# One-hot columns with 113 low values and two digits of the high part; a penalty table; a pick by one maximum

## The chip, the cores and the metric

The kernel runs on one core of a Trainium2 chip. The metric is device time in microseconds (us) of one execution. The program holds four graph layers in one launch; nothing is computed on the host.

## The reference, cut to what matters

There are 6250 nodes with 64 features and 206250 edges sorted by destination. Five times (the four rounds of the first layer and once in the second) a number per node must be brought to every edge by the edge's source:

```
# first layer, four rounds (Wa = att_W, W = conv_W)
logit = (x[src] @ W.T + b) @ Wa[:, :64].T + (x[dst] @ W.T + b) @ Wa[:, 64:].T
a = exp(leaky_relu(logit, 0.2));  n = segment_sum(a, dst);  h = relu(x / where(n == 0, 1, n))
x = rmsnorm(h + x);  x = rmsnorm(x + relu(x @ hW.T + hb))
# second layer
e = (x @ head_w)[src] + (x @ tail_w)[dst] + rel_w[edge_type]
a = softmax of e over the edges of each dst;  out = segment_sum(a * x[src], dst)
# third and fourth layer: segment_sum(x[src], dst) with weights and relu, twice; segment_sum(w * x[src], dst)
```

Both sums split into one scalar per node: p for the source side and q for the destination side. Reading p[src] for all edges is called a pick here. After each layer x is added and normalised.

## The kernel before, in words

An edge list of 128 x 1620 slots lies with 1620 consecutive edges on each partition; column t holds the 128 edges with offset t. Node numbers are split as node = 128 * high + low, with 49 high values.

**Setup.** Each column of source numbers is turned on its side: the low 7 bits (`lowF`) are transposed on PE (L754), cast by ACT (L606) and stored as 1620 rows of 128 bytes in `low_rows` (L394). For one chunk of `CH` = 30 columns, SP loads the chunk's row of 3840 bytes into all 128 partitions of `bcast[:, h]` (a partition broadcast, L399 and L405), DVE compares it with the partition's number (`columns`, L1032), which gives a one-hot matrix in fp8 per column, and SP stores it to `onehots` (L404). There are 54 chunks and two buffers h. SP waits for `oh_made` before it stores a chunk and reloads its `bcast` half; DVE waits for `bc_loaded[h]` and `oh_saved[h]`. All of DVE's later setup stands behind this loop: the starts of the nodes' edge ranges (L1045 to L1067), the edge types (L1082), the one-hot of the high part `oha` for all columns (27 instructions, L1097), then `x_ready` (L1102), for which PE waits to begin the first layer.

**A pick** (five times). PE computes p and q for all nodes (`scalars`, L802: 49 blocks of 128 nodes). DVE splits p into three bf16 pieces (`table`, 128 low values by 49 high values) and hands q to POOL (`spread`). POOL scatters the q of each node to its first edge by 49 indirect DMAs (`scatter_heads`, L558). Meanwhile PE takes the stored one-hot columns, a chunk at a time from two buffers `ohb[:, h]` that SP refills (`pick_loads`, L449, after `pick_psum`): 30 columns with three matmuls each (L815) put, for every edge, the 49 values of p with the edge's low part into PSUM. DVE multiplies these with `oha` (L1166) and sums over the 49 (L1171). PE may write a PSUM half again after `pick_read`, DVE's multiplication. The first two chunks of each pick stand outside the loop. Then come two scans over the edges, the exponential, and `gather_ends` on POOL.

After the picks follow the edge sums with windows (turn, L907 to L1318) and the dense blocks (L928), which the change doesn't touch.

All order is written out by hand: each engine's program is a list in its block, and semaphores tie them. SP issues its DMAs in order.

Of the kernel before, what the change touches and what calls it, by code (L numbers as in the profile page):

```python
# [42 lines left out]
CH = 30  # L43
NCH = TF // CH
PB = 10
# [4 lines left out]
GR = 4  # L50
NQ = 13
# [37 lines left out]
assert 2 * HEAVY + 2 * LIGHT + 1 == NDB and HEAVY + 2 * LIGHT + 1 == TT // (NQ * GR)  # L89
assert NRB * P == E // KC + N and TT % RING == 0 and TF % CH == 0 and NR * TR == TT and TF % TC == 0 and NCH % 2 == 0  # L90
# [12 lines left out]
def gnn(nc, x_in, src, dst, etype, eweight, conv_W, conv_b, att_W, conv_nw, conv_nb, hid_W, hid_b, hid_nw, hid_nb,  # L103
        head_w, head_b, tail_w, tail_b, rel_w, W1_root, W1_rel, b1, W2_root, W2_rel, b2, out):
    with ExitStack() as ctx:
# [14 lines left out]
        low_rows = dram("low_rows", (TF, P), U8)  # L120
# [3 lines left out]
        rowptr_d = dram("rowptr_d", (NP + 16,))  # L124
# [14 lines left out]
        arena = sb("arena", [P, 19845])  # L139
        X = sb("X", [P, NB, F])  # L140
        V = sb("V", [P, NB, F])
        xT = sb("xT", [P, NP])
# [11 lines left out]
        pqs = sb("pqs", [P, NB, 2])  # L154
        table = sb("table", [P, 3, NB], BF16)
        rest = sb("rest", [P, 2, NB])
        spread = sb("spread", [P, NB])
# [46 lines left out]
        lowF = view(2 * TF, TF)  # L204
# [8 lines left out]
        assert at <= 19845  # L213
        oha = arena[:, :].bitcast(U8)[:, 0:TF * NB].rearrange("p (t a) -> p t a", a=NB)
# [6 lines left out]
        assert at <= 19845  # L221
# [5 lines left out]
        assert at <= 19845  # L227
# [9 lines left out]
        ohb = share(0, 1920, U8).rearrange("p (h e) -> p h e", h=2)  # L237
        bcast = share(1920, 1920, U8).rearrange("p (h e) -> p h e", h=2)
        picked = share(3840, 2 * CH * NB).rearrange("p (h t a) -> p h t a", h=2, a=NB)
# [16 lines left out]
        xT8 = xT[:, :].bitcast(U8)  # L256
        xT16 = xT[:, :].bitcast(U16)
# [49 lines left out]
        square_me = sem("square_me"); squared = sem("squared"); next_ready = sem("next_ready"); next_loaded = sem("next_loaded"); half_ready = sem("half_ready"); counted = sem("counted"); pe_ok = sem("pe_ok"); sp_ok = sem("sp_ok"); masked = sem("masked")  # L307
        out_stored = sem("out_stored"); link_done = sem("link_done"); pick_sum = sem("pick_sum")
# [14 lines left out]
        ENDS_PER = 16 * NB  # L323
        NLOAD = 29
        block = ctx.enter_context(nc.Block())
# [8 lines left out]
        def _(sp):  # L334
# [61 lines left out]
            sp.wait_ge(low_stored, 16 * (TF // TC))  # L396
            lows = low_rows.rearrange("(c t) e -> c (t e)", t=CH)
            for h in range(2):
                sp.dma_start(bcast[:, h, :], lows[h, :].partition_broadcast(P)).then_inc(bc_loaded[h], 16)  # L399
# [19 lines left out]
            sp.dma_start(rowptr_d[0:NP].rearrange("(j p) -> j p", p=P), picked[0:NB, 0, :, :].rearrange("j a b -> j (a b)")[:, 0:P]).then_inc(rp_stored, 16)  # L419
            sp.dma_start(rowptr_d[NP:NP + 1].unsqueeze(0), ones_row[0:1, 0:1]).then_inc(rp_stored, 16)  # L420
            sp.wait_ge(rp_stored, 32)
            sp.dma_start(picked[0:NB, 1, :, :].rearrange("j a b -> j (a b)")[:, 0:P], rowptr_d[1:NP + 1].rearrange("(j p) -> j p", p=P)).then_inc(rp_loaded, 16)
# [112 lines left out]
        def _(pool):  # L535
# [8 lines left out]
                           allow_small_or_imprecise_dtypes=True).then_inc(consts, 1)  # L544

# [55 lines left out]
        def _(act):  # L601

            act.wait_ge(memz, 3)
            for c in range(TF // TC):
                act.wait_ge(low_psum, c + 1)
                nc.scalar.copy(VF[0:TC, c * P // 4:(c + 1) * P // 4].bitcast(U8), tb[c % 2][0:TC, 0:P]).then_inc(low_copied, 1)  # L606
# [129 lines left out]
        def _(pe):  # L736
# [14 lines left out]
            for c in range(TF // TC):  # L751
                if c >= 2:
                    pe.wait_ge(low_copied, c - 1)
                nc.tensor.transpose(tb[c % 2][0:TC, 0:P], lowF[:, c * TC:(c + 1) * TC], ident[:, :]).then_inc(low_psum, 1)  # L754
# [4 lines left out]
            for a in range(3):  # L759
# [20 lines left out]
            pe.wait_ge(rp_loaded, 16)  # L780
            nc.tensor.transpose(tb[1][:, 0:NB], picked[0:NB, 1, :, :].rearrange("j a b -> j (a b)")[:, 0:P],
                                ident[0:NB, 0:NB]).then_inc(en_psum, 1)
            pe.wait_ge(last_ready, 1)
# [22 lines left out]
            def pick(k):  # L806
# [176 lines left out]
        def _(dve):  # L983
# [11 lines left out]
            nc.vector.memset(X[:, NB - 1, :], 0.0).then_inc(memz, 1)  # L995
            nc.vector.memset(prevc[:, :], -1).then_inc(memz, 1)
# [6 lines left out]
            link(nc.vector.tensor_scalar(junk.bitcast(I32), srcFi, 127, None, ALU.bitwise_and))  # L1003
            nc.vector.tensor_copy(lowF, junk.bitcast(I32)).then_inc(low_ready, 1)
# [3 lines left out]

            link(nc.vector.tensor_copy(zF, dstFi))
            nc.vector.tensor_copy(lo8, lowF).then_inc(enc_ready, 1)  # L1010
# [13 lines left out]

            dve.wait_ge(tile_row, 48)
# [5 lines left out]
            def columns(h):  # L1031
                nc.vector.tensor_scalar(ohb[:, h, :], bcast[:, h, :], iota_col[:, 0:1], ONE_FP8, ALU.is_equal,  # L1032
                                        ALU.mult).then_inc(oh_made, 1)

            for h in range(2):
                dve.wait_ge(bc_loaded[h], 16)
                columns(h)
            with dve.Fori(1, NCH // 2) as i:
                for h in range(2):
                    dve.wait_ge(bc_loaded[h], i * 16 + 16)  # L1040
# [21 lines left out]
            nc.vector.tensor_copy(starts[:, :], small[:, 2, :]).then_inc(rp_ready, 1)  # L1062
            dve.wait_ge(rp_psum, 1)
            nc.vector.tensor_copy(picked[0:NB, 0, :, :].rearrange("j a b -> j (a b)")[:, 0:P], tb[0][0:NB, 0:P]).then_inc(rp_copied, 1)
            dve.wait_ge(en_psum, 1)
# [25 lines left out]
            dve.wait_ge(oh_made, NCH)  # L1091
            link(nc.vector.memset(xT[F:F + 1, :], 1.0))

            dve.wait_ge(tile_saved, 80)
            dve.wait_ge(w_copied, 4)
            for t in range(0, TF, 2 * CH):
                nc.vector.tensor_tensor(oha[:, t:t + 2 * CH, :], peF[:, t:t + 2 * CH].unsqueeze(2).to_broadcast([P, 2 * CH, NB]),  # L1097
# [346 lines left out]
```

## Time and profile before

| what | value |
|---|---|
| median of 3 runs | 9668.47 us (9647.0 to 9670.61) |
| the profiled execution: its own time / its span | 9664.09 us / 9662.3 us |
| DVE busy | 4775.4 us (49%) |
| PE busy / weight loads | 3862.4 us (40%) / 3295.0 us (34%) |
| POOL busy | 3805.5 us (39%) |
| ACT busy | 1439.2 us (15%) |
| pick: matmuls L815 | 24300, 719.4 us busy |
| pick: DVE product L1166 / sum L1171 | 270 each, 453.5 us / 454.7 us busy |

No engine is busy for half of the span, so the busy shares say little: the program is a row of stages, and each has to be read by itself. The stages that the change touches are setup (0 to 511 us) and the five picks (about 259 us each, at 541, 991, 1437, 1886 and 2367 us). "Remote" and "another core or an unknown queue" in a one-core program mark a wait whose releaser the profile couldn't name.

### The profile page before, as it was taken

The page shows a single profiled execution, that of the slowest core. Times are in us where ns is not written, and L with a number is a line of the kernel's source. Part 1 is how long each engine was busy: PE and PEld are TensorE (multiplying, and loading weights), DVE is VectorE, ACT ScalarE, POOL GpSimd, SP SyncE. Part 2 cuts the span into 40 slices and gives each one's busy share as a digit, 9 for nine tenths or more (in the row PEclk, how much of TensorE's full clock was granted, in tenths as well). Part 3 has the DMA queues.
Part 4 walks back from the last instruction along what each step waited for, and adds up shares of the span by engine and source line. Part 5 has one row for each costly group of instructions (what it writes and reads, how often), then busy time and mean ns, then how long its engine had stood idle before and what let it go on. Part 6 is the DMA issues. An engine that isn't in the chain of part 4 may idle for free.

```text
span 9662.3 us, 177202 instructions
## 1 busy us (share of the span) xinstructions
PE 3862.4 (40%) x64404; PEld 3295.0 (34%) x64404; DVE 4775.4 (49%) x9543; ACT 1439.2 (15%) x3656; POOL 3805.5 (39%) x3797
## 2 busy tenths in 40 slices
PE   0053535252334443333333333999623222222223
PEld 0043535252323332222222223889522222222222
DVE  4556547383457765555555556434333333333334
ACT  4000010101012221111111111646200000000000
POOL 0112121303325555555555553000155556555554
PEclk9986868585765555555555555989755555555555
DMA  6321213030221111111111111534211111111111
GB/s 206 100 68 50 86 31 110 8 111 17 81 66 43 49 40 35 31 37 30 37 31 31 37 30 34 166 116 167 76 20 20 20 20 21 20 21 20 21 20 21
DMA packets 266130, 519.12 MB, mean 54 GB/s; under 512 B 120301, under 2 KB 132255, under 8 KB 265681
## 3 DMA queue, kind: packets, MB, share of 16 engines
q1 hardware_dynamic: 144525, 403.62, 12.8%
q0 software_dynamic: 121216, 111.75, 6.0%
q14 instruction: 320, 2.62, 0.1%
q8 instruction: 69, 1.13, 0.0%
HBM read 413.23 MB, written 105.99 MB: 54 GB/s over the span
## 4 chain that ended last, share of the span: by engine, by line
issue 25%; DVE 23%; PE 15%; another core or an unknown queue 15%; DVEq 15%; DMA 1%; ACT 1%; POOL 1%; SPq 0%; ACTq 0%; POOLq 0%
DVEq L1304 9%; PE psum L928 7%; DVE arena L1318 6%; PE psum L907 5%; DVE U L1166 4%; DVE arena L1298 4%; DVE U L1312 3%; DVE U L1310 3%; DVEq L1318 2%; PE psum L846 1%; DVEq L1319 1%; PE psum L848 1%; PE psum L937 1%; DVEq L1296 1%
## 5 line engine op out<-in xcount | busy, mean ns | idle before, releaser
L588 POOL DMA_INDIRECT arena<-x_d,stage x3224 | 3241.4, 1005 | 3753.5 <-ACT stage L664 2539.9
L907 PE MATMUL psum<-arena 128*65 128x128 f32 (+1 forms) x6448 | 1597.0, 421 | 2235.2 <-DVE arena L1298 1574.6
L1318 DVE TENSOR_TENSOR arena<-psum,arena 65x128 f32 (+1 forms) x3224 | 916.5, 284 | 2400.3 <-issue 871.6
L907 PEld LDWEIGHTS psum<-arena 128*65 128x65 f32 (+1 forms) x6448 | 1242.6, 221 | 2454.7 <-DVE arena L1298 1670.1
L915 PE MATMUL psum<-U 64*128 64x49 bf16 x9472 | 419.5, 215 | 1674.2 <-DVE U L1312 1329.5
L1298 DVE TENSOR_SCALAR arena<-iota_row,edges 128x128 f32<-128x128 f32 x3224 | 901.8, 355 | 334.8 <-issue 240.1
L815 PE MATMUL psum<-table,U 128*128 128x49 bf16 x24300 | 719.4, 186 | 650.6 <-issue 383.4
L915 PEld LDWEIGHTS psum<-U 64*128 64x128 bf16 x9472 | 334.5, 114 | 1868.8 <-DVE U L1312 1495.3
L1310 DVE TENSOR_TENSOR U<-U,iota_bf 128x1024 bf16<-128x1024 bf16 x592 | 724.4, 1224 | 384.9 <-issue 378.2
L815 PEld LDWEIGHTS psum<-table,U 128*128 128x128 fp8e4 x24300 | 675.3, 96 | 694.5 <-issue 684.4
L676 ACT CAST xT<-psum 128x784 uint8<-128x784 f32 x592 | 478.9, 812 | 2566.2 <-remote 1326.2
L928 PE MATMUL psum<-U,arena 128*128 128x64 bf16 x21756 | 665.0, 193 | 31.2 <-DVE arena L1361 23.5
L1166 DVE TENSOR_TENSOR U<-psum,arena 128x1470 f32<-128x1470 f32 x270 | 453.5, 1679 | 445.1 <-remote 355.6
L928 PEld LDWEIGHTS psum<-U,arena 128*128 128x128 bf16 x21756 | 646.8, 98 | 57.2 <-issue 57.1
L566 POOL DMA_INDIRECT gath<-scans_d,ends x196 | 206.1, 1051 | 975.5 <-DMA scans_d<-flats 917.0
L664 ACT COPY stage<-cont 128x4 int32 (+1 forms) x806 | 157.4, 195 | 2472.1 <-remote 1262.7
L558 POOL DMA_INDIRECT heads_d<-spread,starts x245 | 234.8, 958 | 650.8 <-DVE spread L1154 577.6
L1171 DVE TENSOR_REDUCE flats<-U 128x1470 f32 x270 | 454.7, 1684 | 61.2 <-DVE U L1166 60.9
L707 ACT CAST arena<-arena 128x3200 bf16<-128x3200 uint8 x148 | 422.9, 2859 | 285.5 <-PE psum L928 280.5
L1361 DVE CAST arena<-arena 128x3072 bf16<-128x3072 uint8 x148 | 260.5, 1760 | 388.3 <-PE psum L928 388.2
L795 PE MATMUL psum<-ident,X 128*64 128x128 f32 x539 | 97.6, 341 | 591.9 <-DVE X L1135 391.0
L1312 DVE TENSOR_TENSOR U<-flats,iota_bf 128x392 bf16<-128x392 bf16 x592 | 331.5, 560 | 0.5 <-issue 0.3
(245 smaller groups left out, 2416.0 us busy)
## 6 DMA issues: line engine op xcount, KB each, us to landing
U<-onehots SPq DMA_DIRECT2D x270, 480.0 KB, 3.3
arena<-adj_d SPq DMA_DIRECT2D x148, 784.0 KB, 4.3
adj_d<-xT SPq DMA_DIRECT2D x37, 1568.0 KB
arena<-x_d,stage POOLq DMA_INDIRECT x3224
U<-low_rows SPq DMA_DIRECT2D x54, 480.0 KB, 4.5
onehots<-U SPq DMA_DIRECT2D x54, 480.0 KB, 2.7
x_d<-X SPq DMA_DIRECT2D x3, 1568.0 KB, 9.1
flats<-heads_d SPq DMA_DIRECT2D x5, 810.0 KB, 4.9
```

Source lines behind the costliest of these rows:

```text
L588: nc.gpsimd.indirect_dma_start(out=rowbuf[:, h * GR + j, 0:F], out_offset=None, in_=x_d[u], in_offset=bass.IndirectOffsetOnAxis(ap=stage[: ...
L676: nc.scalar.copy(adj[:, half, :, :, k * UC:(k + 1) * UC], psum[:, 2 * (k % 2):2 * (k % 2) + 2, 0:UC * NB].rearrange("p w (s a) -> p w a s" ...
L815: mm = nc.tensor.matmul(pb[h * NBK + b][:, t * NB:(t + 1) * NB], ohb[:, h, c:c + P].bitcast(FP8), table[:, r, :], start=(r == 0), stop=(r ...
L907: nc.tensor.matmul(psum[0:M, sum_bank(h), j * WIN:(j + 1) * WIN], rowbuf[:, h * GR + j, 0:M], onewin[:, (h % WR) * GR + j, :], start=True, ...
L915: mm = nc.tensor.matmul(psum[:, 2 * (k % 2) + w, c * NB:(c + 1) * NB], ohlo[KC * w:KC * w + KC, k % OHR, c, :], ohhi[KC * w:KC * w + KC, k ...
L928: mm = nc.tensor.matmul(pb[r % 2][:, 0:F], adjb[:, r % 2, a * P:(a + 1) * P], pieces[:, k, a * F:(a + 1) * F], start=(a == 0 and k == 0), ...
L1166: nc.vector.tensor_tensor(picked[:, h, :, :].rearrange("p (b t) a -> p b t a", t=PB), banks, oha[:, bass.ds(t, CH), :].rearrange("p (b t) ...
L1298: ins = nc.vector.tensor_scalar(onewin[:, ((h + 1) % WR) * GR + j, :], iota_row[:, :], edges[:, 0, h + 1, j:j + 1], edges[:, 1, h + 1, j:j ...
L1304: bases = nc.values_load_multi_w_load_instructions(g_base[0:1, bass.ds(tile, GR)], engines=[mybir.EngineType.DVE], min_val=0, max_val=N - ...
L1310: nc.vector.tensor_tensor(ohlo[:, k % OHR, :, :], loT[:, col].unsqueeze(2).to_broadcast([P, UC, P]), iota_bf[:, :].unsqueeze(1).to_broadca ...
L1312: nc.vector.tensor_tensor(ohhi[:, k % OHR, :, :], hiT[:, col].unsqueeze(2).to_broadcast([P, UC, NB]), iota_bf[:, 0:NB].unsqueeze(1).to_bro ...
L1318: nc.vector.tensor_tensor(win, psum[0:M, sum_bank(h), j * WIN:(j + 1) * WIN], win, ALU.add).then_inc(added, 1)
```

## The change

A node number is now split as node = 113 * high + low, and high (0 to 55) as 8 * first + second. Of the 128 rows of a one-hot column, 113 stand for low, 7 for the first digit and 8 for the second. The table has a row for each: a low row holds p for the 56 high values; a digit row holds -2^126 in every column whose own digit is another, and 0 elsewhere. The matmul thus gives p in the one column that fits and something very negative in the other 55, and a pick is one maximum over 56. `oha`, its 27 instructions, and the product L1166 are gone. A chunk has 27 columns (60 chunks). DVE works the digits out of the source number; they are stored as three planes (`digit_rows`), and `bcast` is loaded in three DMAs, of 113, 7 and 8 partitions. p and q are computed for 56 blocks of 113 nodes, and the scatter has 56 indirect DMAs of 113 rows.

```diff
-CH = 30
+CH = 27
-PB = 10
+PB = 9
+LO = 113
+H1 = 7
+H2 = 8
+HI = H1 * H2
+BELOW = -2.0 ** 126
@@ SP: the planes and the broadcast loads
-            for c in range(TF // TC):
-                sp.wait_ge(low_copied, c + 1)
-                sp.dma_start(low_rows[c * TC:c * TC + TC, :], VF[0:TC, c * P // 4:(c + 1) * P // 4].bitcast(U8)).then_inc(low_stored, 16)
+            for k in range(3):
+                sp.wait_ge(digits_ready, k + 1)
+                sp.dma_start(digit_rows[k].rearrange("(c t) e -> t c e", t=TC),
+                             digits8[0:TC, k, :].rearrange("t (c e) -> t c e", e=P)).then_inc(low_stored, 16)
+            parts_of = [(0, LO), (LO, LO + H1), (LO + H1, P)]
+            def digits_in(h, chunk):
+                for k, (lo, hi) in enumerate(parts_of):
+                    sp.dma_start(bcast[lo:hi, h, :], rows_of[k][chunk, :].rearrange("a e -> (a e)").partition_broadcast(hi - lo)).then_inc(bc_loaded[h], 16)
...
-                    sp.dma_start(bcast[:, h, :], lows[bass.ds(i * 2 + h, 1), :].rearrange("a e -> (a e)").partition_broadcast(P)).then_inc(bc_loaded[h], 16)
+                    digits_in(h, bass.ds(i * 2 + h, 1))
@@ POOL
-                for j in range(NB):
-                    nc.gpsimd.indirect_dma_start(out=heads_d, out_offset=bass.IndirectOffsetOnAxis(ap=starts[:, j:j + 1], axis=0),
-                                                 in_=spread[:, j:j + 1], in_offset=None).then_inc(heads_done, 16)
+                for j in range(HI):
+                    nc.gpsimd.indirect_dma_start(out=heads_d, out_offset=bass.IndirectOffsetOnAxis(ap=heads_at[0:LO, j:j + 1], axis=0),
+                                                 in_=spread[0:LO, j:j + 1], in_offset=None).then_inc(heads_done, 16)
@@ PE
-                for j in range(NB):
-                    mm = nc.tensor.matmul(pb[0][:, 2 * j:2 * j + 2], xT[0:F + 1, j * P:(j + 1) * P], uv[:, k, :],
+                for j in range(HI):
+                    mm = nc.tensor.matmul(pb[0][:, 2 * j:2 * j + 2], xT[0:F + 1, j * LO:j * LO + P], uv[:, k, :],
@@ DVE: 13 instructions of 108x1920 for the digits and 10 small ones are new; then
-                nc.vector.tensor_scalar(ohb[:, h, :], bcast[:, h, :], iota_col[:, 0:1], ONE_FP8, ALU.is_equal,
+                nc.vector.tensor_scalar(ohb[:, h, :], bcast[:, h, :], digit[:, 0:1], ONE_FP8, ALU.is_equal,
-            for t in range(0, TF, 2 * CH):
-                nc.vector.tensor_tensor(oha[:, t:t + 2 * CH, :], peF[:, t:t + 2 * CH].unsqueeze(2).to_broadcast([P, 2 * CH, NB]),
-                                        iota_row[:, 0:NB].unsqueeze(1).to_broadcast([P, 2 * CH, NB]), ALU.is_equal).then_inc(masked, 1)
-                link(nc.vector.tensor_copy(table[:, 0, :], pqs[:, :, 0]))
+                link(nc.vector.scalar_tensor_tensor(rest[:, 2, :], pqs[:, :, 0], is_lo[:, 0:1], other[:, 2, :], ALU.mult, ALU.add))
+                link(nc.vector.tensor_copy(table[:, 0, :], rest[:, 2, :]))
-                        nc.vector.tensor_tensor(picked[:, h, :, :].rearrange("p (b t) a -> p b t a", t=PB), banks,
-                                                oha[:, bass.ds(t, CH), :].rearrange("p (b t) a -> p b t a", t=PB),
-                                                ALU.mult).then_inc(pick_read, 1)
-                        nc.vector.tensor_reduce(peF[:, bass.ds(t, CH)], picked[:, h, :, :], AX, ALU.add).then_inc(pick_sum, 1)
+                        nc.vector.tensor_reduce(peF[:, bass.ds(t, CH)].rearrange("p (b t) -> p b t", t=PB), banks, AX,
+                                                ALU.max).then_inc(pick_read, 1)
```

SP's order in the loop that builds the one-hot columns, before (U<-low_rows is the broadcast load of `bcast`, onehots<-U the store):

```order
L404 ISA [waits oh_made]
L404 DMA onehots<-U 128x3840
L405 REGISTER_ALU
L405 DMA U<-low_rows 128x3840
L404 REGISTER_ALU [waits oh_made]
L404 DMA onehots<-U 128x3840
L405 ISA
L405 DMA U<-low_rows 128x3840
```

The same place in the changed kernel, for one of the two buffers:

```order
L426 ISA [waits oh_made]
L426 DMA onehots<-U 128x3456
L418 REGISTER_ALU
L418 DMA U<-digit_rows 113x3456
L418 REGISTER_ALU
L418 DMA U<-digit_rows 7x3456
L418 REGISTER_ALU
L418 DMA U<-digit_rows 8x3456
L426 REGISTER_ALU [waits oh_made]
```

One load of 128 partitions became three, of 113, 7 and 8, behind the same wait.

DVE's order at the end of setup, before (arena<-flats,iota_row is `oha`; row_a at the end is `x_ready`):

```order
L1086 MEMSET row_b 1x129 [waits link_done]
L1089 MEMSET lastc 128x1 [waits drows]
L1092 MEMSET xT 1x6272 [waits oh_made]
L1097 TENSOR_TENSOR arena<-flats,iota_row 128x2940 [waits w_copied,tile_saved,link_done]
L1097 TENSOR_TENSOR arena<-flats,iota_row 128x2940 x26
L1101 TENSOR_SCALAR reset<-cont 128x1620 [waits masked]
L1102 MEMSET row_a 1x128 [waits link_done]
```

The same place in the changed kernel:

```order
L1146 MEMSET row_b 1x129 [waits link_done]
L1149 MEMSET lastc 128x1 [waits drows]
L1152 MEMSET xT 128x71 [waits oh_made]
L1153 MEMSET xT 1x6343 [waits link_done]
L1155 TENSOR_SCALAR reset<-cont 128x1620 [waits tile_saved,link_done]
L1156 MEMSET row_a 1x128 [waits link_done]
```

The 27 instructions of L1097 are gone, and the wait for `tile_saved` now stands directly before L1155.

DVE's pick loop, before (U<-psum,arena is the product, flats<-U the sum):

```order
L1166 ISA [waits pick_psum]
L1166 TENSOR_TENSOR U<-psum,arena 128x1470
L1171 ISA [waits pick_read]
L1171 TENSOR_REDUCE flats<-U 128x30
L1164 REGISTER_ALU
```

And in the changed kernel (flats<-psum is the maximum):

```order
L1216 UNCONDITIONAL_BRANCH
L1216 ISA
L1221 ISA [waits pick_psum]
L1221 TENSOR_REDUCE flats<-psum 128x27
L1219 REGISTER_ALU
```

Two instructions with a wait of DVE on itself between them became one, which reads PSUM.

## Rows read from the trace of the kernel before

**Rows 1.** The page: span, and the chain that ended last, by engine.

```profile
span 9662.3 us, 177202 instructions
issue 25%; DVE 23%; PE 15%; another core or an unknown queue 15%; DVEq 15%; DMA 1%; ACT 1%; POOL 1%; SPq 0%; ACTq 0%; POOLq 0%
```

**Rows 2.** Timeline of DVE in setup: start, us, engine, line, operation, count, [idle before].

```profile
94.80 4.35 DVE L1032 TENSOR_SCALAR U<-U,iota_col 128x3840 uint8<-128x3840 uint8 x2 [10.93 <-DMA U<-low_rows]
...
296.58 2.22 DVE L1032 TENSOR_SCALAR U<-U,iota_col 128x3840 uint8<-128x3840 uint8 x1 [1.60 <-DMA U<-low_rows]
...
424.91 84.63 DVE L1097 TENSOR_TENSOR arena<-flats,iota_row 128x2940 uint8<-128x2940 f32 x27
```

**Rows 3.** Timeline of setup: SP's stores and first loads; PE's first transpose.

```profile
83.21 6.66 SPq L394 DMA_DIRECT2D low_rows<-V  x15
90.91 0.84 SPq L399 DMA_DIRECT2D U<-low_rows  x2
510.98 4.99 PE L795 MATMUL psum<-ident,X 128*64 128x128 f32 x24 [116.86 <-DVE row_a L1102]
```

**Rows 4.** DMA issues: KB each, median us from issue to landing.

```profile
U<-onehots SPq DMA_DIRECT2D x270, 480.0 KB, 3.3
U<-low_rows SPq DMA_DIRECT2D x54, 480.0 KB, 4.5
x_d<-X SPq DMA_DIRECT2D x3, 1568.0 KB, 9.1
```

**Rows 5.** Windows: stretch, its length, PE clock, mean share of 16 DMA engines, GB/s.

```profile
37.00:39.00 2.00, 1.00 1.01 418
59.00:65.00 6.00, 1.00 0.30 70
2774.00:2778.00 4.00, 0.50 0.30 65
103.00:298.00 195.00, 1.00 0.76 257
```

**Rows 6.** Timeline: SP's loads of 128 and 124 partitions, and the waits for two of them.

```profile
33.20 0.35 SPq L373 DMA_DIRECT2D arena<-src_pad  x1
52.24 12.76 SPq L379 DMA_DIRECT2D arena<-ew_pad  x1
81.81 1.96 DVE L1027 CAST arena<-arena 124x1664 f32<-124x1664 int32 x2 [26.71 <-DMA arena<-ew_pad]
2787.49 3.10 PE L883 MATMUL psum<-ident,V 124*128 124x124 f32 x13 [30.72 <-DMA V<-scans_d]
```

**Rows 7.** Timeline of the first pick: scalars, scatter, the first chunks.

```profile
520.68 19.63 PE L802 MATMUL psum<-uv,xT 65*128 65x2 f32 x98 [0.36 <-ACT xT L630]
541.11 0.99 POOL L558 DMA_INDIRECT heads_d<-spread,starts  x1 [179.52 <-DVE spread L1154]
601.74 0.96 POOL L558 DMA_INDIRECT heads_d<-spread,starts  x1 [0.30 <-issue]
610.36 1.69 DVE L1166 TENSOR_TENSOR U<-psum,arena 128x1470 f32<-128x1470 f32 x1 [68.26 <-remote]
614.23 6.15 PE L815 MATMUL psum<-table,U 128*128 128x49 bf16 x180 [1.29 <-DMA U<-onehots]
```

**Rows 8.** Timeline of its loop: paced by the loads first, then by DVE; its end.

```profile
628.15 4.84 PE L815 MATMUL psum<-table,U 128*128 128x49 bf16 x180 [1.51 <-DMA U<-onehots]
634.33 2.46 PE L815 MATMUL psum<-table,U 128*128 128x49 bf16 x90 [1.33 <-DMA U<-onehots]
...
641.10 2.46 PE L815 MATMUL psum<-table,U 128*128 128x49 bf16 x90 [1.09 <-DVE U L1166]
642.78 1.68 DVE L1166 TENSOR_TENSOR U<-psum,arena 128x1470 f32<-128x1470 f32 x1
...
800.68 3.53 DVE L1179 TENSOR_TENSOR_SCAN V<-cont,flats 128x1620 f32<-128x1620 f32 x1
```

**Rows 9.** Groups by line: DVE's sum in the pick.

```profile
L1171 DVE TENSOR_REDUCE flats<-U 128x1470 f32 x270 | 454.7, 1684 | 61.2 <-DVE U L1166 60.9 <-issue 0.2
```

More of the change, by code:

```diff
@@ L89 @@
 assert 2 * HEAVY + 2 * LIGHT + 1 == NDB and HEAVY + 2 * LIGHT + 1 == TT // (NQ * GR)
+assert LO + H1 + H2 == P and LO * HI >= N and PB * HI <= 512
 assert NRB * P == E // KC + N and TT % RING == 0 and TF % CH == 0 and NR * TR == TT and TF % TC == 0 and NCH % 2 == 0
@@ L119, in gnn @@
         ew_pad = dram("ew_pad", (EP,))
-        low_rows = dram("low_rows", (TF, P), U8)
+        digit_rows = dram("digit_rows", (3, TF, P), U8)
         onehots = dram("onehots", (NCH, P, CH * P), U8)
@@ L153, in gnn @@
         ends = sb("ends", [P, NB], I32)
[L154 to L157, printed above, removed]
+        heads_at = sb("heads_at", [P, HI], I32)
+        table = sb("table", [P, 3, HI], BF16)
+        rest = sb("rest", [P, 3, HI])
+        spread = sb("spread", [P, HI])
+        digit = sb("digit", [P, 1])
+        is_lo = sb("is_lo", [P, 1])
+        edge_of = sb("edge_of", [P, 2])
+        other = sb("other", [P, 3, HI])
+        far_row = sb("far_row", [1, LO * HI - NP])
         gath = sb("gath", [P, NB])
@@ L203, in gnn @@
         dstFi = view(TF, TF, I32)
-        lowF = view(2 * TF, TF)
+        srcF = view(2 * TF, TF)
         etyF = view(3 * TF, TF, I32)
@@ L212, in gnn @@
         base_i = arena[0:1, 0:TT].bitcast(I32)
-        assert at <= 19845
-        oha = arena[:, :].bitcast(U8)[:, 0:TF * NB].rearrange("p (t a) -> p t a", a=NB)
+        assert at <= 19360
+        digits8 = view(at, 3 * (TF // TC) * P // 4, U8).rearrange("p (k x) -> p k x", k=3); at += 3 * (TF // TC) * P // 4
+        assert at <= 19360
+        srcR = VF[0:TC, 0:(TF // TC) * P]
+        dig = [xT[0:TC, i * (TF // TC) * P:(i + 1) * (TF // TC) * P] for i in range(3)]
         acc = arena[0:F + 1, 0:NP + WIN]
@@ L220, in gnn @@
         g_w = view(at, TT); at += TT
-        assert at <= 19845
+        assert at <= 19360
         at = NP + WIN
@@ L235, in share @@
             return v if dt == F32 else v.bitcast(dt)
-        ohb = share(0, 1920, U8).rearrange("p (h e) -> p h e", h=2)
-        bcast = share(1920, 1920, U8).rearrange("p (h e) -> p h e", h=2)
-        picked = share(3840, 2 * CH * NB).rearrange("p (h t a) -> p h t a", h=2, a=NB)
+        ohb = share(0, CH * P // 2, U8).rearrange("p (h e) -> p h e", h=2)
+        bcast = share(1920, CH * P // 2, U8).rearrange("p (h e) -> p h e", h=2)
+        rowbox = share(3840, 3 * P).rearrange("p (h e) -> p h e", h=3)
         lo8 = share(6780, TF // 4, U8)
@@ L544, in _ @@
                            allow_small_or_imprecise_dtypes=True).then_inc(consts, 1)
+            nc.gpsimd.iota(other[:, 0, :], pattern=[[1, H1], [0, H2]], base=LO, channel_multiplier=-1,
+                           allow_small_or_imprecise_dtypes=True).then_inc(consts, 1)
+            nc.gpsimd.iota(other[:, 1, :], pattern=[[0, H1], [1, H2]], base=LO + H1, channel_multiplier=-1,
+                           allow_small_or_imprecise_dtypes=True).then_inc(consts, 1)
             pool.wait_ge(rp_ready, 1)
@@ L1025, in _ @@
+            for r in range(2):
+                link(nc.vector.tensor_scalar(other[:, r, :], other[:, r, :], 0.0, edge_of[:, r:r + 1], ALU.not_equal, ALU.mult))
+            link(nc.vector.tensor_tensor(other[:, 2, :], other[:, 0, :], other[:, 1, :], ALU.add))
             dve.wait_ge(tile_row, 48)
@@ L1061, in _ @@
             link(nc.vector.tensor_tensor(small[:, 2, :], small[:, 2, :], small[:, 3, :], ALU.add))
-            nc.vector.tensor_copy(starts[:, :], small[:, 2, :]).then_inc(rp_ready, 1)
+            nc.vector.memset(row_b[:, 0:1], 0.0).then_inc(rp_ready, 1)
             dve.wait_ge(rp_psum, 1)
-            nc.vector.tensor_copy(picked[0:NB, 0, :, :].rearrange("j a b -> j (a b)")[:, 0:P], tb[0][0:NB, 0:P]).then_inc(rp_copied, 1)
-            dve.wait_ge(en_psum, 1)
+            nc.vector.tensor_copy(rowbox[0:NB, 0, :], tb[0][0:NB, 0:P]).then_inc(rp_copied, 1)
+            dve.wait_ge(en_psum, 2)
+            link(nc.vector.tensor_copy(heads_at[0:LO, :], tb[1][0:LO, P:P + HI]))
             link(nc.vector.tensor_scalar(small[:, 4, :], tb[1][:, 0:NB], -1.0, None, ALU.add))
```

94 lines of the change are left out of this document (60 added, 34 removed).

## The prediction

> **What bounds the kernel now.** I read the page first. No engine is busy for half of the span, and the chain that ended last is split over DVE, PE, waits and issue with none above a quarter [rows 1]: the program is a row of stages, and each has its own limit. The change touches two kinds of stage, setup and the five picks, so I read those in timelines.
>
> Setup is a chain. `low_rows` is stored from 83.21 us on, the first broadcast load is issued at 90.91 us when the stores have landed [rows 3], and DVE makes its first one-hot chunk at 94.80 us and its last at 296.58 us, done at 298.80 us. That is 204.0 us for 54 chunks, 3.78 us each, of which DVE works 2.22 us; the rest is idle time that a DMA of `low_rows` ends [rows 2]. So this loop is paced by the turn of load, compare and store, not by DVE. DVE then goes on to `oha`, which takes 84.63 us [rows 2]. PE, which begins the first layer at 510.98 us, had waited 116.86 us for DVE [rows 3]: all of this stands on the path.
>
> A pick has three stretches. 98 matmuls of `scalars` take 19.63 us. POOL's 49 scatters run from 541.11 to 602.70 us, a pitch of (601.74 - 541.11) / 48 = 1.263 us; only 7.66 us after the last does DVE get its first product, at 610.36 us [rows 7]. Then comes the loop, until the scan starts at 800.68 us: 190.3 us. At first PE waits for the loads, with 6.18 us for two chunks (628.15 to 634.33), and from about 641 us for DVE [rows 8], whose product of 1.68 us [rows 8] and sum of 1.68 us [rows 9] with their gaps make 190.3 / 54 = 3.52 us a chunk.
>
> **The broadcast load.** This is the part that decides. Until now one load put a row of 3840 bytes on 128 partitions. Now there are three, of 113, 7 and 8 partitions. The trace has loads of two partition counts. The loads of 128 partitions (L373, issued at 33.20 us [rows 6]) ran at a DMA share of 1.01 and 418 GB/s: all 16 engines. The loads of 124 partitions (L379) ran at 0.30 and 70 GB/s, and a second set at 2774 us at 0.30 and 65 GB/s [rows 5]; DVE and PE waited 26.71 and 30.72 us for them [rows 6]. Their rows are of 512 bytes, but short rows alone don't do that: `x_d<-X`, with 128 partitions and rows of 256 bytes, brings 1568 KB in 9.1 us [rows 4], which is 176 GB/s. A share of 0.30 is 4.8 engines, other DMAs among them, so about four work. 
>
> The trace shows that much for 124 and 128 only. The Trainium skill ("DMA: Bandwidth & Descriptors", section "Why a DMA increments its semaphore by 16 and not by 1") states such a rule: the count is the largest number up to 16 that divides the slowest dimension of both sides, with 127 partitions given as one engine. By that rule 113 partitions are one engine too, which speaks against this change; the 124-partition loads agree with it (four engines, share 0.30), and no run here yet shows a prime count.
>
> What a row costs one engine: with rows of 6480 bytes (1620 words of 4 bytes) 418 / 16 = 26.1 GB/s, which is 248 ns; with rows of 512 bytes 70 / (0.30 x 16) = 14.6 GB/s, which is 35 ns [rows 5]. On the line between them 3456 bytes cost 140 ns. Per chunk the busiest engine carries 113 rows of the large load, one of each small load, and its 8 of the 128 rows of the store: 123 rows, 17.2 us. The two buffers keep it busy throughout: while DVE works on one, the load of the other is in the queue. Bounds: 16.3 us at 26.1 GB/s; 20.1 us at the rate of the loop of before, 257 GB/s at a share of 0.76, 21.1 GB/s per busy engine [rows 5]; 29.1 us at 14.6 GB/s. The loop of before has rows of nearly this length, but its transfers are short (480 KB in 4.5 us [rows 4]) and their starts count as busy; a single engine with a full queue is closer to the streams, so I take 17.2 us and keep 20.1 us as a bound that may well come.
>
> The first load: one store of 15 parts took 7.7 us from its first issue to the load (83.21 to 90.91 us [rows 3]); three planes do the work of three, but overlap. I take 8 us more, 98.9 us (bounds 1 and 15.4 us more). The 13 new DVE operations that make the digits, of 108x1920 elements, are 15 us by DVE's rate there (1.96 us for two casts of 124x1664, so 1.13 us each); they stand ahead of a wait of 26.71 us [rows 6], which hides them.
>
> End of the loop: 98.9 + 60 x 17.2 + 5 for the last compare and store = 1136 us against 298.8 us: **+837 us**. Behind it on DVE stand the edge ranges, the types and `x_ready`, so every microsecond goes on to PE and the first layer; nothing else there is long enough to hide it.
>
> **`oha`.** 27 instructions go: **-84.6 us**. PE's wait of 116.86 us for DVE is longer than that, so it is all gain. The small new DMAs and two memsets of setup: +1.5 us.
>
> **The pick.** One maximum over 27 x 56 = 1512 elements from PSUM, by the product's 1.69 us for 1470, is 1.73 us [rows 7], against 3.36. So DVE no longer paces the loop, and what is late next is the load: the 6.18 us for two chunks that the loop shows at its start, PE's 2.46 us for one chunk and 3.72 us of turn for its buffer, of which 3.3 us are the transfer [rows 4, 8]. Now PE has 81 matmuls of 56 columns instead of 90 of 49: 81 x 27.3 ns = 2.21 us if columns cost nothing, 2.53 us if in proportion; I take 2.37. The turn is between 3.35 us (a tenth fewer bytes) and 3.72; I take 3.5. 30 times 5.87 us is 176 us: -14 us (bounds -23 and -3). `scalars`: 14 matmuls more at 0.20 us, +2.8 us. The scatter: 7 more at 1.263 us, +8.8 us, and the loop begins behind it as before (+0.6 us if POOL's time goes with the rows, 56 x 113 against 49 x 128). The table's pieces are slightly wider, +0.4 us. Together -2 us, five times: **-10 us** (bounds -100 and +50).
>
> **Sum.** The profiled execution took 9664.1 us, 0.05% below the median, so I correct nothing. 9664.1 + 837 - 84.6 + 1.5 - 10 = 10,408, rounded to 10,410 us, 7.7% slower.
>
> **Rivals.**
> *The 113 rows go to all engines.* Then the engine with most has 8 + 1 + 1 + 8 = 18 rows, 2.5 us, and the turn sets the pace as before: 3.78 us a chunk, a little less for fewer bytes, a little more for two more issues, 3.85 us. The loop ends at 98.9 + 231 + 5 = 335 us, +36 us, and the time is 9664.1 + 36 - 84.6 + 1.5 - 10 = 9607 us, 0.6% faster. For it: the trace has no prime count. Against it: 124 rows were not spread over all engines either, though 8 on each of 15 and 4 on the last would have been possible.
> *Whatever isn't a multiple of 16 gets a quarter of the engines.* The trace's two counts fit this as well. 29 + 1 + 1 + 8 = 39 rows, 5.5 us a chunk, +133 us in the loop, 9704 us, 0.4% slower.
> The pick can't overturn the first term: its bounds are 150 us apart, against 837.
> The point from which the sign turns is a chunk of (298.8 + 84.6 - 1.5 + 10 - 103.9) / 60 = 4.8 us: one engine is far above it, 16 are below it, four just above.
>
> **How the numbers follow.** One engine: 0.86. All engines: 0.09. A quarter: 0.03. Something else, such as a load that is cut in another way: 0.02. Under the likeliest the time runs from 10,350 us (16.3 us a chunk) to 10,585 us (20.1), and with the pick's and the first load's bounds from 10,280 to 10,650. The far bound of 29.1 us would give 11,120; I take the range up to 10,900 us, a chunk of 25.4 us, and it begins at 10,280 us. What lies outside are the two rivals and that far end. A measurement of this kernel can tell 0.3%, 29 us. Faster by more: 0.09, the first rival; within: 0.02, between the two rivals; slower: 0.89.
>
> **What would show it.** In the setup of the changed kernel DVE's L1091 comes every 17 us, 2 us of work behind 15 of waiting for `bcast`'s load, and the window's DMA share is near one sixteenth to one tenth. The load of 113 partitions takes tens of microseconds from issue to landing, the ones of 7 and 8 no more than it. Behind the loop the stages follow in their old distances, less 85 us. In the picks DVE's maximum takes about 1.7 us, PE waits for `onehots`, two chunks take 5.9 us, and the first maximum comes some 8 us after the last scatter. I am wrong if a chunk takes less than 4.8 us, and wrong in size if the engine's row isn't 130 to 165 ns. If the load is as long as said but the end moves less, something I took for the path had room.

## The result, and the profile after

The changed kernel took 10,108 us (median of 8 runs, 10,097 to 10,122) against 9665 us: a ratio of 1.0462, 95% interval 1.0451 to 1.0474. It is slower, as forecast, but the forecast of 10,410 us with a range from 10,280 us was too slow by 300 us. The profiled execution has a span 429.8 us longer than before (10,092.1 against 9662.3). Where that comes from can be read off in three places.

Setup first: timeline of the changed kernel, the first and last one-hot chunk on DVE, and the end of setup; then the window of that loop (PE clock, share of 16 DMA engines, GB/s at the row's end).

```profile
103.66 2.02 DVE L1091 TENSOR_SCALAR U<-U,digit 128x3456 uint8<-128x3456 uint8 x1 [23.36 <-DMA U<-digit_rows]
...
1067.33 2.02 DVE L1091 TENSOR_SCALAR U<-U,digit 128x3456 uint8<-128x3456 uint8 x1 [14.20 <-DMA U<-digit_rows]
...
1196.12 1.00 DVE L1155 TENSOR_SCALAR reset<-cont 128x1620 f32<-128x1620 f32 x1
1197.21 0.17 DVE L1156 MEMSET row_a<- 1x128 f32 x1
...
1197.52 2.77 PE L824 MATMUL psum<-ident,X 128*64 128x128 f32 x12 [32.33 <-DVE row_a L1156]
```

```profile
110.00:1060.00 950.00, 0.00 (x0) 0.00 (x0) 117.16 (x58) 73.62 (x86) 0.00 (x0) 1.00 0.14 54
```

A chunk takes (1067.33 - 103.66) / 59 = 16.33 us, of which DVE works 2.02; the rest is a wait for the load. Before it was 3.81 us by the same measure, (296.58 - 94.80) / 53 [rows 2], at a DMA share of 0.76 and 257 GB/s [rows 5]; now it is 0.14 and 54 GB/s. The loop ends at 1069.3 us instead of 298.8: **+770.5 us**. The first layer begins on PE at 1197.52 us instead of 510.98 [rows 3], +686.5 us: the 84.63 us of L1097 are gone from between.

Then the first pick: timeline of POOL's scatter (L586), PE's matmuls and DVE's maximum, with the scatter's last DMA, chunks behind it, and the scan that ends the loop.

```profile
1228.07 2.38 POOL L586 DMA_INDIRECT heads_d<-spread,heads_at  x1 [95.81 <-DVE spread L1208]
...
1230.50 6.19 PE L844 MATMUL psum<-table,U 128*128 128x56 bf16 x162 [2.99 <-DVE table L1214]
1230.76 2.36 POOL L586 DMA_INDIRECT heads_d<-spread,heads_at  x1 [0.30 <-issue]
...
1234.87 1.73 DVE L1221 TENSOR_REDUCE flats<-psum 128x1512 f32 x1 [4.43 <-PE psum L844]
...
1398.54 2.36 POOL L586 DMA_INDIRECT heads_d<-spread,heads_at  x1 [0.30 <-issue]
...
1425.10 1.74 DVE L1221 TENSOR_REDUCE flats<-psum 128x1512 f32 x1 [2.09 <-PE psum L844]
...
1431.09 1.73 DVE L1221 TENSOR_REDUCE flats<-psum 128x1512 f32 x1 [2.17 <-PE psum L844]
...
1441.15 3.53 DVE L1230 TENSOR_TENSOR_SCAN V<-cont,flats 128x1620 f32<-128x1620 f32 x1
```

The first product had come 69.2 us after the scatter's start, 7.66 us behind its end [rows 7]; the first maximum comes 6.8 us after the start, while the scatter still has 166 us to go. PE's first 162 pairs run through in 6.19 us. So the pick is shorter by that wait, although its loop is longer (206.3 us from 1234.87 to 1441.15, against 190.3). From DVE's copy of `spread` to the scan the five picks take 213.6, 212.5, 214.0, 215.1 and 305.7 us, together 1160.9; before 260.0, 259.8, 259.9, 260.1 and 360.5, together 1400.3: **-239.4 us**. (The fifth takes some 100 us more than the other four, not about 259 us as said ahead of the prediction: 74 gathers follow its scatter, see below.) What is left of the 429.8 is 429.8 - 686.5 + 239.4 = -17 us. The stretches between the picks add up to 0.3 us more than before; what follows the fifth pick takes 6917.6 us instead of 6935.2. The change touches nothing there, and the cause of these 18 us stays open; in the four runs of the last group below the same stages took 6923 to 6936 us.

### The profile page after: what moved, and what is told of

It reads as the page before. It is cut to its first block and busy times, and to the rows that moved or that the text cites. A ratio compares the mean times of both kernels' runs of the same rounds, so it can differ in the third digit from the quotient of the medians.

```text
span 10092.1 us, 177386 instructions
## 1 busy us (share of the span) xinstructions
PE 3876.1 (38%) x64475; PEld 3321.6 (33%) x64475; DVE 4349.8 (43%) x9309; ACT 1443.8 (14%) x3656; POOL 4242.2 (42%) x3834
## 5 line engine op out<-in xcount | busy, mean ns | idle before, releaser
L586 POOL DMA_INDIRECT heads_d<-spread,heads_at x280 | 659.2, 2354 | 695.2 <-DVE spread L1208 494.5
L844 PE MATMUL psum<-table,U 128*128 128x56 bf16 x24300 | 725.8, 189 | 425.5 <-DMA U<-onehots 272.6
L1221 DVE TENSOR_REDUCE flats<-psum 128x1512 f32 x300 | 520.0, 1733 | 626.1 <-PE psum L844 534.2
L576 POOL DMA_INDIRECT xT<-dst_pad,starts x49 | 47.5, 968 | 1083.0 <-DVE starts L1107 1068.4
L1091 DVE TENSOR_SCALAR U<-U,digit 128x3456 uint8<-128x3456 uint8 x60 | 121.2, 2020 | 867.8 <-DMA U<-digit_rows 867.8
```

What stands on the lines that cost most here:

```text
L844: mm = nc.tensor.matmul(pb[h * NBK + b][:, t * HI:(t + 1) * HI], ohb[:, h, c:c + P].bitcast(FP8), table[:, r, :], start=(r == 0), stop=(r ...
L1221: nc.vector.tensor_reduce(peF[:, bass.ds(t, CH)].rearrange("p (b t) -> p b t", t=PB), banks, AX, ALU.max).then_inc(pick_read, 1)
```

## What held PE up before

Rows of the kernel before, windows of L815 alone (length, PE, weight loads, clock, DMA share, GB/s), show what the 68 us were:

```profile
541.00:545.20 4.20, 2.88 (x61) 2.64 (x61) 0.50 0.01 0
550.00:560.00 10.00, 1.47 (x17) 1.15 (x15) 0.50 0.02 0
580.00:590.00 10.00, 0.81 (x4) 0.41 (x4) 0.50 0.02 0
610.00:612.00 2.00, 1.81 (x44) 1.80 (x44) 0.50 0.32 42
```

PE did 61 matmuls in the first 4 us, then 17, then 4 in ten, while POOL issued a scatter DMA each 1.263 us; once the scatter was over it did 44 in 2 us, at the same clock (0.50, the lower of the two levels). The DMA engines were idle meanwhile (0.02), and the profile shows nothing that PE waited for ("issue"); it did one instruction, a weight load or a matmul, each 1.40 us:

```profile
588.49 0.20 PE L815 MATMUL psum<-table,U 128*128 128x49 bf16 x1 [2.60 <-issue]
589.89 0.10 PEld L815 LDWEIGHTS psum<-table,U 128*128 128x128 fp8e4 x1 [2.70 <-issue]
```

And in the changed kernel's own fifth pick the same comes back when the 56 scatters of 113 rows end and 74 gathers of 128 rows (L606) begin:

```profile
3040.24 2.36 POOL L586 DMA_INDIRECT heads_d<-spread,heads_at  x1 [0.30 <-issue]
...
3040.54 2.25 PE L844 MATMUL psum<-table,U 128*128 128x56 bf16 x81 [0.98 <-DMA U<-onehots]
3042.90 0.99 POOL L606 DMA_INDIRECT xT<-rec_d,slot_rec  x1 [0.30 <-issue]
...
3074.06 0.20 PE L844 MATMUL psum<-table,U 128*128 128x56 bf16 x1 [2.57 <-issue]
3076.86 0.20 PE L844 MATMUL psum<-table,U 128*128 128x56 bf16 x1 [2.60 <-issue]
...
3125.98 1.74 DVE L1221 TENSOR_REDUCE flats<-psum 128x1512 f32 x1 [81.31 <-remote]
```

My theory from here: a load with 113 partitions goes to one DMA engine, which costs 770 us; and a scatter of 113 rows goes to one engine too, which POOL issues slowly (2.36 us) and which leaves PE free. (POOL's time and the free PE held; the one engine of the scatter did not, as its packets show below.) The rival for the second: the pick is shorter because of the single maximum.

## The experiments

The ratios are to the kernel before, run again beside each group. Its median was 9522 us beside the first four runs, 9687 us beside the next four and 9666 us beside the last four, so times are compared within a group. The difference lies behind the fifth pick, in stages that take 6781 to 6809 us in the profiles of the first four runs and 6918 us or more in all others; picks with the same scatter agree across groups within 2%, so lengths of picks can be set side by side.

**The load: fix112.** `parts_of` cut so that 112 and 1 partitions stand for 113.

```diff
-parts_of = [(0, LO), (LO, LO + H1), (LO + H1, P)]
+parts_of = [(0, 0, LO - 1), (0, LO - 1, LO), (1, LO, LO + H1), (2, LO + H1, P)]
```

> The changed kernel, with the low plane loaded in two DMAs, of 112 partitions and of 1, beside those of 7 and 8. Equal shares (a load goes to as many engines as divide its partitions): 112 goes to 16 engines, the busiest has 7 + 1 + 1 + 1 + 8 = 18 rows of 133 ns, 2.4 us, so that a chunk takes about 3.9 us, as in the kernel before, and the loop of 60 some 235 us instead of 966 us: 735 us less than the changed kernel, about 9370 us, which is 3% under the kernel before. Rival (the chunk is slow because three broadcast loads stand where one stood, or because they read three planes): four loads are no better than three, 16 us a chunk, no change against the changed kernel (10,100 us).

Measured: 9206 us, ratio 0.9669 (0.9653 to 0.9685). The last chunk, in DVE's timeline:

```profile
316.12 2.02 DVE L1091 TENSOR_SCALAR U<-U,digit 128x3456 uint8<-128x3456 uint8 x1 [1.53 <-DMA U<-digit_rows]
```

From the first chunk at 95.43 us that is 3.74 us a chunk, with one DMA more. The number of loads and planes costs nothing that shows in a chunk; the 113 cost it all. Its picks (213.3 us) are those of the changed kernel.

**The load in the kernel before: before_113_15 and before_122_6.** Only the broadcast load is cut.

```diff
-sp.dma_start(bcast[:, h, :], ... .partition_broadcast(P))
+for lo, hi in ((0, 113), (113, P)):      # the other run: 122
+    sp.dma_start(bcast[lo:hi, h, :], ... .partition_broadcast(hi - lo))
```

> The kernel before, with each broadcast load cut into 113 and 15 partitions and nothing else. Equal shares: one engine has 113 + 1 + 8 = 122 rows of 3840 bytes, 148 ns each by 26 GB/s, 18.0 us a chunk against 3.78, so 54 x 14.2 = +768 us, about 10,430 us. Rival (the cost is from the planes or from three loads): no more than a microsecond a chunk, up to +54 us.

> The kernel before, with each broadcast load cut into 122 and 6 partitions. Equal shares: 122 = 2 x 61, two engines, the busier has 61 + 1 + 8 = 70 rows of 148 ns, 10.3 us a chunk, 54 x 6.6 = +354 us, about 10,020 us. Rival one (what is no multiple of 16 goes to a quarter of the engines): 31 + 2 + 8 = 41 rows, 6.1 us, +123 us, 9,790 us. Rival two (only prime counts are slow): no change.

Measured: 10,270 us, +747 us, ratio 1.079 (1.0768 to 1.0812); and 9860 us, +338 us, 1.036 (1.0335 to 1.0385). First and last chunk of each, DVE's timeline (L1034 is L1032 of before):

```profile
108.73 2.22 DVE L1034 TENSOR_SCALAR U<-U,iota_col 128x3840 uint8<-128x3840 uint8 x1 [25.98 <-DMA U<-low_rows]
...
1051.75 2.22 DVE L1034 TENSOR_SCALAR U<-U,iota_col 128x3840 uint8<-128x3840 uint8 x1 [15.49 <-DMA U<-low_rows]
```

```profile
103.54 2.22 DVE L1034 TENSOR_SCALAR U<-U,iota_col 128x3840 uint8<-128x3840 uint8 x1 [18.83 <-DMA U<-low_rows]
...
645.08 2.22 DVE L1034 TENSOR_SCALAR U<-U,iota_col 128x3840 uint8<-128x3840 uint8 x1 [7.94 <-DMA U<-low_rows]
```

17.79 us a chunk for 122 rows on the busiest engine, 10.22 us for 70: 146 ns a row in both, 26.3 GB/s. Two engines for 122 = 2 x 61, one for 113; a quarter of the engines (6.1 us) is ruled out, and so is that only primes are slow. The rule that the prediction took from the Trainium skill ("DMA: Bandwidth & Descriptors", section "Why a DMA increments its semaphore by 16 and not by 1") gives the same two counts, one engine for 113 and two for 122, and these runs agree with it.

**The scatter: before_scatter_113, _112 and _124.** The kernel before with fewer rows in each of the 49 DMAs.

```diff
-... IndirectOffsetOnAxis(ap=starts[:, j:j + 1], axis=0), in_=spread[:, j:j + 1], ...
+... IndirectOffsetOnAxis(ap=starts[0:113, j:j + 1], axis=0), in_=spread[0:113, j:j + 1], ...
```

> The kernel before, with each of the 49 indirect DMAs of a pick's scatter cut to the first 113 of its 128 rows; the q of 15 nodes in 128 isn't scattered. Scatter theory (an indirect DMA of 113 rows leaves PE free, one of 128 rows holds it up): DVE's first product comes some 7 us after the scatter's start instead of 69.7, and the loop then goes at DVE's 3.52 us a chunk as before, so 62 us less a pick, five times, about -300 us, 9,360 us; POOL's pitch is 2.66 us instead of 1.26. Rival (the pick's gain is the single maximum's, or that of shorter chunks): the first product still waits until the scatter is over, no change within 30 us.

> The kernel before, with the 49 scatters of a pick cut to the first 112 of 128 rows, one row less than in the run with 113; the q of 16 nodes in 128 isn't scattered. Engine theory (what holds PE up is an indirect DMA that is dealt to all 16 engines; 112 = 16 x 7 is, 113 isn't): POOL's pitch goes back to about 1.26 us, and the first product waits for the end of the scatter, some 70 us; no change against the kernel before within 0.5%. Rival (fewer rows or bytes leave PE free): like the run with 113 rows, 2.8% faster, first product after 5 us.

> The kernel before, with the scatters cut to 124 rows, which 4 engines take in equal parts; the q of 4 nodes in 128 isn't scattered. Engine theory, in its plain form (only a DMA on all 16 engines holds PE up): PE runs free, the first product comes 5 to 10 us after the scatter's start and the time falls by 2.5 to 3.5%, more than with 113 rows if four engines end a scatter sooner than one. Its stricter form (any DMA on more than one engine does): the first product waits for the scatter's end, no gain.

Measured: 113 rows 0.9717 (0.9700 to 0.9733), 112 rows 0.9987 (0.9976 to 0.9998), 124 rows 0.9844 (0.9815 to 0.9872). The first DMA and the first product of each, from the timelines:

```profile
535.43 2.38 POOL L558 DMA_INDIRECT heads_d<-spread,starts  x1 [179.46 <-DVE spread L1154]
...
540.31 1.69 DVE L1166 TENSOR_TENSOR U<-psum,arena 128x1470 f32<-128x1470 f32 x1 [4.16 <-PE psum L815]
```

```profile
536.92 0.95 POOL L558 DMA_INDIRECT heads_d<-spread,starts  x1 [179.16 <-DVE spread L1154]
...
606.14 1.69 DVE L1166 TENSOR_TENSOR U<-psum,arena 128x1470 f32<-128x1470 f32 x1 [68.27 <-remote]
```

```profile
540.87 1.34 POOL L558 DMA_INDIRECT heads_d<-spread,starts  x1 [178.89 <-DVE spread L1154]
...
547.22 1.69 DVE L1166 TENSOR_TENSOR U<-psum,arena 128x1470 f32<-128x1470 f32 x1 [5.63 <-remote]
```

One row less, 112 for 113, and PE stands again for 68 us: it is how the count divides, not the amount. The pick with 113 rows takes 203.9 us without any maximum, less than the changed kernel's 213.6 (213.3 in fix112, of the same group): the rival falls. With 124 rows I expected all or nothing; it is in between. The first product is early, but the pick takes 229 us, since PE then runs in bursts of some 24 pairs between DMAs of 1.31 us, issued 1.6 us apart.

What the "engine theory" of these expectations assumes, that a scatter of 113 rows goes to one DMA engine and one of 124 to four, the traces do not bear out. The row of POOL's DMA queue (packets, MB, share of 16 engines' time) over the first scatter, in the kernel before and with 113 rows:

```profile
q0 software_dynamic: 1536, 0.03, 1.9%
```

```profile
q0 software_dynamic: 2318, 0.35, 27.1%
```

One engine is at most 6.25% of sixteen, so 27.1% is more than four engines' work. And 49 x 113 rows of 4 bytes are 0.022 MB, where the queue shows 0.35, some sixteen times as much. That fits sixteen engines that each take a whole share, and the share is 113 rows, since 113 can't be cut in equal parts (31 rows for 124, 7 for 112, 8 for 128). The page's count of bytes written to HBM does not grow (105.98 MB against 105.99), so what becomes of the surplus packets is not shown. POOL's time goes with the share: 0.96 us for 8 rows, 0.94 for 7, 1.31 for 31, 2.35 for 113. So the count slows POOL, and it does not keep the scatter off the other engines.

**Spread or rate, and what of PE: before_paced and before_pe_loop.**

```diff
 nc.gpsimd.indirect_dma_start(...).then_inc(heads_done, 16)
+pool.wait_ge(heads_done, ENDS_PER * n + 16 * (j + 1))        # before_paced
+with pe.Fori(0, 40) as z:                                    # before_pe_loop, ahead of the first chunk
+    for r in range(6):
+        nc.tensor.matmul(pb[0][:, 0:NB], ohb[:, 0, 0:P].bitcast(FP8), table[:, r % 3, :], start=True, stop=True)
+for z in range(196):                                         # before_pe_loop, DVE, behind table_ready
+    nc.vector.memset(gath[32 * (z // 49):32 * (z // 49) + 1, z % 49:z % 49 + 1], 0.0)
```

> The kernel before, with POOL waiting for each scatter of 128 rows to land before it issues the next; nothing is left out. It tells whether the rate of the scatters or their spread over the engines holds PE up. Rate: at a pitch of 2.7 us or more, as in the run with 113 rows, PE runs free, the first product comes within 10 us, and the time falls by some 250 us (2.6%). Spread: PE gets on a little faster at most while the scatter lasts, and the first product comes when the 90th matmul is through, between 30 us and the scatter's end at 49 x 2.7 = 132 us or later; the time is the same or up to 350 us longer.

> The kernel before, with two additions while the scatter runs: ahead of its first chunk PE runs a loop of 6 matmuls 40 times (their results are overwritten by the chunk), and DVE does 196 writes of one element each after the table is ready. It tells what of PE is held up. If PE waits for its code (the first chunks stand outside the loop, each matmul a new instruction): the small loop runs at full pace, 240 pairs in some 15 us, and only the chunk behind it crawls at 0.7 to 1.4 us an instruction. If it is anything that each executed instruction needs: the small loop crawls as well after its first 60 pairs, until the scatter's end. DVE: if it crawls too, the 196 writes take over 60 us instead of some 15; if only PE is held up, they don't.

Measured: paced, 9346 us, 0.9656 (0.9628 to 0.9684), 342 us less with nothing left out. The scatters have all 128 rows as before, only each waits for the last:

```profile
541.24 0.97 POOL L558 DMA_INDIRECT heads_d<-spread,starts  x1 [1.44 <-DMA heads_d<-spread,starts]
543.62 0.96 POOL L558 DMA_INDIRECT heads_d<-spread,starts  x1 [1.42 <-DMA heads_d<-spread,starts]
543.94 1.69 DVE L1167 TENSOR_TENSOR U<-psum,arena 128x1470 f32<-128x1470 f32 x1 [4.15 <-PE psum L816]
```

So it is the rate, and the engine theory falls: at 2.4 us a DMA and more PE is free (a pick takes 195.1 us, DVE's pace), at 1.26 it isn't. With 113 rows POOL did not wait for landings, and PE was free at 2.66 us and more from DMA to DMA, so it is not the waiting itself either. In the other run (9899 us, one run) both additions crawl; rows from the middle of the scatter:

```profile
569.48 0.06 DVE L1165 MEMSET gath<- 1x1 f32 x1 [1.35 <-issue]
...
570.16 0.20 PE L827 MATMUL psum<-table,U 128*128 128x49 bf16 x1 [2.60 <-issue]
...
570.87 0.06 DVE L1165 MEMSET gath<- 1x1 f32 x1 [1.33 <-issue]
...
571.57 0.10 PEld L827 LDWEIGHTS psum<-table,U 128*128 128x128 fp8e4 x1 [2.70 <-issue]
```

DVE and PE take turns, 0.70 us from one to the other, so that each does one instruction per 1.40 us; PE alone was no faster (above). A loop of six matmuls crawls like straight code, which speaks against late code of PE's; I read it as something that each instruction of either engine needs and that POOL's indirect DMAs fill. In the kernel before PE was free again at 610.2 us, 69.1 us after the first of 49 DMAs: 1.41 us each, more than the 1.26 us at which POOL sent them. The same figure comes out of two other counts: in the fifth pick of the kernel before, with 49 scatters and 74 gathers, PE was free after 172.6 us, 1.40 us for each of 123; in low112 below, with 56 scatters, after 78.7 us, 1.41 us each. So the DMAs seem to drain at 1.40 us each, one instruction of PE and of DVE with each. What this shared thing is, no row shows; since every run was recorded, it also stays open whether the recording takes part.

**The change without the 113: low112, low112_paced, low112_pairs, and before_pairs.** 112 x 56 = 6272 nodes still fit.

```diff
-LO = 113
+LO = 112
+pool.wait_ge(heads_done, ENDS_PER * n + 16 * (j + 1))       # low112_paced; in the pairs runs only if j % 2,
+                                                            # and after every second gather of L606 as well
```

> The changed kernel with 112 low values instead of 113 (112 x 56 = 6272 nodes still fit), so that the large load and the scatter both have 112 partitions, which 16 engines take in equal parts; the row of the one-hot column that is over falls to the second digit and is always zero. Nothing else is changed. It tells what the change is worth without the 113. My theory: chunks of 3.8 us in setup as in the run fix112 (the first pick begins 60 us sooner than in the kernel before); but the scatter is again dealt to 16 engines at a pitch of 1.26 us, 56 x 1.26 + 8 = 78 us until the first maximum, then a loop of some 177 us: 255 us a pick against 260. Together some 80 us under the kernel before, 0.8%. Rival (the gain of a pick comes from the maximum): as fix112, 3.3% under.

> The same with 112 low values, and POOL waits for each scatter to land before it issues the next, as in the run before_paced. My theory: the first maximum comes after 7 us, and since a scatter on 16 engines is over at once, the loads go undisturbed and the loop runs at the 5.9 us for two chunks that the changed kernel shows after its scatter: 177 us, 185 us a pick. The gathers behind the fifth scatter (74, not paced) still cost that pick 80 us. About 445 us under the kernel before, 4.6%. Rival (the scatter slows the loads on 16 engines as it does on one): a loop of 206 us as in the changed kernel, 290 us under, 3.0%.

> The same with 112 low values, with POOL waiting after every second scatter, and after every second of the 74 gathers that follow the fifth: a mean pitch of about 1.85 us. If what holds PE and DVE up is a queue that 1.26 us per DMA overfills and that takes 1.40 us for each (49 scatters from 541.1 to 609.5 us in the kernel before), 1.85 us is slow enough: the picks are as in low112_paced, 185 us, and the fifth is as short as the others: 525 us under the kernel before, 5.4%. Rival (the queue takes over 1.85 us): PE crawls in part, as with 124 rows, picks of 215 us or more, less gain than low112_paced in the first four.

> The kernel before with the same waits after every second scatter and gather, nothing else changed and nothing left out. My theory: five picks of 195 us at DVE's pace, 65 us less in four of them and 165 in the fifth: 425 us under the kernel before, 4.4%. The distance to low112_pairs, some 100 us, is then what the maximum, the digits and the dropped instructions of L1097 are worth by themselves. Rival as for low112_pairs: picks of 215 us or more.

Measured: 0.9905 (0.9881 to 0.9929), 0.9577 (0.9561 to 0.9593), 0.9595 (0.9579 to 0.9612), 0.9648 (0.9632 to 0.9664). With 112 low values and nothing else, a pick takes 254.8 us and its first maximum waits for the scatter again:

```profile
551.21 1.73 DVE L1220 TENSOR_REDUCE flats<-psum 128x1512 f32 x1 [74.27 <-remote]
```

Paced, a pick takes 191.2 us, in a loop of 186.0 us where I had said 177. In pairs it takes 207 to 209 us: two DMAs 1.24 us apart still stop PE for a moment, as the rows of low112_pairs show.

```profile
533.13 0.94 POOL L585 DMA_INDIRECT heads_d<-spread,heads_at  x1 [0.30 <-issue]
...
533.21 0.32 PE L847 MATMUL psum<-table,U 128*128 128x56 bf16 x6 [0.23 <-issue]
...
533.97 0.32 PE L847 MATMUL psum<-table,U 128*128 128x56 bf16 x6 [0.45 <-issue]
```

My size for the pairs (1.85 us is slow enough) was wrong. I read it as each second DMA meeting the first; no run has DMAs evenly 1.9 us apart, so whether the mean pitch or the pairing decides stays open. The fifth pick gains (239 us against 289 us in low112_paced), the first four lose 16 us each. before_pairs missed in the same way: its first four picks took 209 to 213 us instead of 195, and it stands 56 us behind low112_pairs where I had said some 100. low112_paced has the lowest time, 9262 us, 4.2% under the kernel before; low112_pairs, 9275 us, is only 0.15% behind it.

## Why the prediction was right in sign and wrong in size

- **One engine for 113 partitions: right**, shown by fix112 and before_113_15. The row's price was 140 ns forecast, 16.33 us / 123 = 133 ns measured; that is 51 us. The sum also had 60 turns where from the first chunk to the last there are 59, 17 us more. With the first chunk 5 us later than said, that makes +770.5 for +837, 66 us of the error. The sign to look for, a DMA share of one sixteenth to one tenth, counted too little of what the store's 128 rows add: all 256 rows of a chunk at 133 ns are 2.1 engines, a share of 0.13, and it was 0.14.
- **`oha`: right**, -84.6 us, and the small things of setup +0.6 for +1.5.
- **The maximum: right**, 1.73 us. **The loop's pace: right where it is undisturbed**: behind the scatter two chunks take 5.99 us (1425.10 to 1431.09) for 5.87. But the scatter of 113 rows lasts through most of the loop, and over the whole loop the mean is 6.9 us (in low112, whose loop runs after the scatter, it is 178.9 / 30 = 6.0).
- **The scatter: this step failed.** "7 more at 1.263 us, +8.8 us, and the loop begins behind it as before". It didn't begin behind it: POOL's DMA took 2.36 us instead of 0.96, and at that rate PE was free, as before_paced shows with 128 rows. With loop and wait together the picks gave 239 us where my terms for the same stretch gave 24 (-14, +8.8 and +0.4, five times): 215 us of the error. What I had just read from the loads, that 113 has no equal parts, I didn't ask of the scatter, which has 113 rows as well and whose pitch I left at that of 128; and I took the 68 us before DVE's first product as a delay that follows the scatter, without asking what PE waited for.
- The remaining 32 us of 314 (10,408 against the profiled execution's 10,093.9): 14 are the longer `scalars`, five times +2.8 forecast, where the stretches between the picks came out 0.3 us longer together; 18 lie behind the fifth pick, where nothing was changed, and stay open.
- **The rivals**: 16 engines and a quarter are ruled out by before_113_15 and before_122_6. That the pick "can't overturn the first term" held, but its bounds (-100 to +50) didn't: -239. The range began too high for its own terms as well: 10,350 less 90 for the pick's bound and 7 for the first load's is 10,253, not 10,280; the result lies below both.

The change as it stands is thus mostly two effects of one number, 113: a loss of 770 us on the loads and a gain of some 40 us a pick on the scatter. What the digits and the maximum are worth by themselves is seen without it: 0.95% in low112 (0.7 to 1.2). In its profile that is 66 us in setup (the 84.6 us of L1097, less a loop that ends 19 us later) and 22 us in the five picks together.

## What to carry to other kernels

Choose partition counts of SP's loads by how they divide: 112 or 128 use all 16 engines, 122 two, 113 one. When a count changes, look at every DMA that has it, the indirect ones too: there it changed POOL's time for a DMA, and with it the rate. And where PE or DVE show single instructions with "issue" before them while POOL sends indirect DMAs back to back, try letting each DMA wait for the last: that alone was worth 3.4% here.

## What the runs showed of the hardware that I had not expected

- Indirect DMAs of 128 or 112 rows each 1.24 to 1.26 us hold PE to one instruction per 1.40 us, and DVE as well where it has work (before_pe_loop); each 2.4 us or more, they don't. Between them, 1.6 us apart (124 rows) or in pairs, PE stops in part.
- POOL's time for an indirect DMA goes with how its rows divide: 0.96 us (128), 0.94 (112), 1.31 (124), 2.35 (113). With 113 rows its packets took 27.1% of the 16 engines' time and carried 16 times the rows' bytes, against 1.9% with 128.
- A row on a single engine costs 146 ns at 3840 bytes and 133 ns at 3456, 26 GB/s, the same as a sixteenth of the 418 GB/s [rows 5] that all engines gave.
